# The opening of a gated mixture-of-experts block laid out anew, with later offsets and x loads moved

## The chip, the cores and the metric

The kernel runs on one core of a Trainium2 chip. The metric is the device time of one execution in microseconds (us). The median of three runs before the change is 258.44 us (257.39 to 263.38).

## The reference

x is 32 sequences of 128 positions of 128 features. Every position picks one of 32 context matrices by an index that all sequences share:

```
x = x + tanh(g_xattn) * einsum('bsd,sod->bso', layernorm(x), ctx[itok])
n = layernorm(x)
shared = relu(n @ sW1 + sb1) @ sW2 + sb2
probs  = softmax(n @ router_W + router_b);   keep the three largest of 15
routed = sum over experts e of probs_kept[e] * (relu(n @ eW1[e] + eb1[e]) @ eW2[e] + eb2[e])
x = x + tanh(g_ffn) * (shared + routed)
```

All 15 experts and the shared one (16 "units") are computed for all tokens; gates of experts not chosen are zero.

## The kernel before, in words

The positions are cut into 8 chunks of 16 positions x 32 sequences, 512 tokens. Each chunk c has 16 steps u, one a unit. In step u TensorE does `first(c, u)`: three matmuls of 128x512 into one of four z banks (high and low parts of w1 and x2, L584 to L586), and then `second`, three matmuls of the unit five steps earlier (`LAG = 5`) into the one y bank (L611 to L613). Between them VectorE scales z by the gate (`scale`, L1130) into t, ScalarE makes the high part (`hi_t`, L867), and the low part (`low`) is made by GpSimd (L417) or, for the units in `dve_lo`, by VectorE (L1139). A z bank is free again once its unit is scaled, so TensorE runs at most four units ahead of VectorE.

Everything else of later chunks is fitted into the steps by tables (`AB_1`, `A_2`, `B_USUAL`, ...; `plan(c)`), which give for each engine the step behind which a piece stands. Engines are otherwise in program order and wait on semaphores. For chunk c+3 this is stats1, the layernorm statistics of x (VectorE, L967, step 3 from chunk 2 on) and its rsqrt (GpSimd, step 4, ahead of that step's low part). For chunk c+2: norm1, transpose, cross product with the gathered context (L503, step 4) and its addition, statistics and norm2. For chunk c+1: transpose of x2 (L523), high and low parts, router, logits (step 4), exps, the three largest (step 5), sums and gates (steps 6 and 7, L1077 to L1103), transposes of the gates by TensorE (L560, step 9; in chunk 0 step 12), copies by ScalarE (L818, L822).

The gates must stand on all partitions. They are written to DRAM (`write_gates`) and read back broadcast in five groups, 3.75 MB a chunk (`spread_gates`, L281); a group waits for the scale that last reads its place in the chunk before, the last group for scale 15. In chunk 0 experts 0 to 3 are spread on the chip instead: a matmul by a selector column into one of two PSUM banks in turn (`spread_directly`, L626) and a copy on ScalarE (`copy_spread`, L846).

All DMA is issued by SyncE (SP) in order, but for a few at the start and end: loads, `gather(c)` (16 transfers of 64 KB within SBUF, L264), gates, stores of chunks, and x loads (four transfers of 64 KB, L247). x of chunks 4 to 7 shares its memory with the raw w1 and can only be loaded once this is split.

The opening (0 to some 32 us): the context is transposed, chunk 0's 16 slices are picked and scaled on the chip (L904 ScalarE 4, L1194 VectorE 12), the cross product of chunk 0 runs in halves (`cross_first`), then its norm, transposes, high and low parts (`hi_first`, `lo_first`), `first_two` with the router, and gates of chunk 0. Matmuls on the identity (`keep_awake`, L679) fill waits of TensorE. The offsets (second biases plus w2 times first biases) are 16 matmuls of one or 16 columns (`offsets`, L662, L665); VectorE splits them (L1158), TensorE turns them (L672), and `offsets_of(c)` adds them times the gates to y (L637). Where the code says

```
                    if c == 0 and 11 <= u <= 13:
                        offsets(range(5 * (u - 11), 5 * (u - 10)))
```

this is the step they stand in.

## Time and profile before

| | |
|---|---|
| the profiled execution | 257.55 us |
| its span, first to last instruction | 255.8 us |
| mean granted TensorE clock | 0.981 |
| TensorE matmul busy | 238.1 us (93%) |
| VectorE | 185.1 us (72%) |
| ScalarE | 138.8 us (54%) |
| GpSimd | 165.7 us (65%) |
| DMA, mean | 183 GB/s |

The times below are us from the span's start. "Busy" counts an engine's instructions; two matmuls overlap in the pipeline, so the distance between starts, not the duration, is what a matmul costs. In brackets behind a row stands how long the engine had been idle and what released it. The granted clock is a share of 2.4 GHz: 0.50 is 1.2 GHz.

### The profile page before, as it was taken

How to read it: one execution, taken by the hardware profiler on the slowest of the kernel's cores; microseconds unless marked ns; L12 is line 12 of the kernel's file. 1: busy time of each engine (PE TensorE's matmuls, PEld its weight loads, DVE VectorE, ACT ScalarE, POOL GpSimd, SP SyncE). 2: the span in 40 equal slices, each digit the busy share in tenths (PEclk: the TensorE clock that was granted, in tenths of full speed). 3: DMA queues.
4: the chain of work that ended last, by engine and by line, in shares of the span. 5: the costliest groups of instructions: out<-in, count | busy, mean ns of one | idle time of the engine just before them, and what ended most of it. 6: DMA issues, size and time to landing. Idle time of an engine off the chain costs nothing.

```text
span 255.8 us, 4813 instructions
## 1 busy us (share of the span) xinstructions
PE 238.1 (93%) x1349; PEld 189.7 (74%) x1349; DVE 185.1 (72%) x526; ACT 138.8 (54%) x264; POOL 165.7 (65%) x182
## 2 busy tenths in 40 slices
PE   7777896999989996999999999999999999999992
PEld 7755663788768885878887887788778888887881
DVE  3577489667677865896799778977797688745561
ACT  2265675555663784246844684387527653554431
POOL 2226389945985776559674967587648865797840
PEclk9998897999999999999999999999999999999997
DMA  6993279306975299318931794179306911690101
GB/s 187 287 309 93 81 275 314 104 19 220 335 261 141 78 318 374 92 47 316 375 90 47 269 377 137 33 224 368 127 9 166 424 64 32 215 410 8 41 1 41
DMA packets 30540, 46.73 MB, mean 183 GB/s; under 512 B 4377, under 2 KB 23098, under 8 KB 28466
## 3 DMA queue, kind: packets, MB, share of 16 engines
q1 hardware_dynamic: 29936, 46.17, 54.1%
q10 hardware_dynamic: 578, 0.26, 0.5%
q8 instruction: 11, 0.18, 0.3%
q14 instruction: 15, 0.12, 0.1%
HBM read 36.73 MB, written 2.34 MB: 153 GB/s over the span
## 4 chain that ended last, share of the span: by engine, by line
PE 79%; DVE 6%; POOL 4%; DMA 3%; issue 3%; ACT 2%; SPq 1%; DVEq 0%; POOLq 0%; ACTq 0%
PE z L584 11%; PE y_bank L611 11%; PE y_bank L612 11%; PE y_bank L613 11%; PE z L586 11%; PE z L585 11%; DMA gates_all<-in_ctx 3%; PE att_bank L503 3%; PE flip_bank L467 1%; PE att_bank L560 1%; DVE t_all L1130 1%; PE small_bank L665 1%; PE small_bank L646 1%; POOL t_lo L417 1%; PE small_bank L546 1%
## 5 line engine op out<-in xcount | busy, mean ns | idle before, releaser
L417 POOL TENSOR_TENSOR t_lo<-t_all,t_hi 128x512 fp32r<-128x512 f32 x99 | 129.9, 1324 | 52.3 <-ACT t_hi L867 51.7
L867 ACT ACTIVATE t_hi<-t_all 128x512 fp32r<-128x512 f32 x128 | 78.9, 627 | 76.0 <-DVE t_all L1130 74.7
L1130 DVE SCALAR_TENSOR_TENSOR t_all<-z,neg_b1T,gates_all 128x512 f32<-128x512 f32 x120 | 87.8, 744 | 31.4 <-PE z L586 23.9
L584 PE MATMUL z<-x_hi,w_hi 128*128 128x512 f32 x126 | 53.7, 426 | 0.0
L611 PE MATMUL y_bank<-t_hi,w_hi 128*128 128x512 f32 x128 | 51.2, 400 | 2.4 <-POOL t_lo L417 2.2
L613 PE MATMUL y_bank<-t_lo,w_hi 128*128 128x512 f32 x128 | 51.0, 398 | 0.0
L612 PE MATMUL y_bank<-t_hi,w_lo 128*128 128x512 f32 x128 | 50.9, 398 | 0.0
L586 PE MATMUL z<-x_hi,w_lo 128*128 128x512 f32 x126 | 50.3, 399 | 0.0
L585 PE MATMUL z<-x_lo,w_hi 128*128 128x512 f32 x126 | 50.1, 397 | 0.0
L1139 DVE TENSOR_TENSOR t_lo<-t_all,t_hi 128x512 fp32r<-128x512 f32 x29 | 24.8, 856 | 9.1 <-ACT t_hi L867 9.1
L611 PEld LDWEIGHTS y_bank<-t_hi,w_hi 128*128 128x128 f32 x128 | 24.3, 190 | 8.7 <-ACT t_hi L867 2.6
L613 PEld LDWEIGHTS y_bank<-t_lo,w_hi 128*128 128x128 f32 x128 | 24.2, 189 | 5.7
L584 PEld LDWEIGHTS z<-x_hi,w_hi 128*128 128x128 f32 x126 | 24.2, 192 | 5.7 <-issue 1.2
L612 PEld LDWEIGHTS y_bank<-t_hi,w_lo 128*128 128x128 f32 x128 | 24.3, 190 | 5.6
L586 PEld LDWEIGHTS z<-x_hi,w_lo 128*128 128x128 f32 x126 | 24.0, 191 | 5.7
L585 PEld LDWEIGHTS z<-x_lo,w_hi 128*128 128x128 f32 x126 | 24.3, 193 | 4.0
L770 ACT ACTIVATE xn<-x_sb,shift,rstd 128x128 f32<-128x128 f32 x28 | 12.2, 483 | 5.1 <-POOL shift L398 5.1
L758 ACT ACTIVATE xn<-x_sb,shift,rstd 128x128 f32<-128x128 f32 x28 | 12.1, 482 | 1.6 <-POOL shift L376 1.5
L1043 DVE TENSOR_TENSOR x_lo<-flip_bank,x_hi 128x512 fp32r<-128x512 f32 x7 | 4.8, 690 | 7.6 <-ACT x_hi L799 7.6
L503 PE MATMUL att_bank<-ctx_of_pos,xnT 128*32 128x128 f32 x224 | 7.6, 275 | 2.1 <-issue 2.1
L369 POOL TENSOR_TENSOR rstd<-var_eps,minus_half 128x4 f32<-128x4 f32 x8 | 8.8, 1100 | 0.7
L503 PEld LDWEIGHTS att_bank<-ctx_of_pos,xnT 128*32 128x32 f32 x224 | 5.7, 109 | 4.4 <-issue 3.3
(149 smaller groups left out, 266.3 us busy)
## 6 DMA issues: line engine op xcount, KB each, us to landing
gates_all<-gates_scratch SPq DMA_DIRECT2D x16, 1024.0 KB, 7.2
ctx_of_pos<-ctxT SPq DMA_DIRECT2D x112, 64.0 KB, 3.6
gates_all<-gates_scratch SPq DMA_DIRECT2D x14, 512.0 KB, 4.9
gates_all<-gates_scratch SPq DMA_DIRECT2D x8, 768.0 KB, 8.9
gates_all<-in_ctx SPq DMA_DIRECT2D x4, 512.0 KB, 6.6
x_sb<-in_x SPq DMA_DIRECT2D x30, 64.0 KB, 3.2
out_dram<-out_sb SPq DMA_DIRECT2D x28, 64.0 KB, 1.7
x_sb<-in_L_ffn_eW SPq DMA_DIRECT2D x1, 512.0 KB, 5.3
```

What stands on the lines that cost most here:

```text
L417: pool.tensor_tensor(t_lo[n][:, :], t[n], t_hi[n][:, :].bitcast(F32), ALU.subtract).then_inc(t_lo_made_pool, 1)
L503: mm = nc.tensor.matmul(att_bank[32 * q:32 * q + 32, i * D:(i + 1) * D], xnT[:, i, 32 * q:32 * q + 32], ctx_of_pos[c % 2][:, TILES * q + i ...
L584: nc.tensor.matmul(zu, w1_hi[:, u, :], x2_hi[p][:, :], start=True, stop=False)
L585: nc.tensor.matmul(zu, w1_hi[:, u, :], x2_lo[p][:, :], start=False, stop=False)
L586: nc.tensor.matmul(zu, w1_lo[:, u, :], x2_hi[p][:, :], start=False, stop=True).then_inc(z_done, 1)
L611: nc.tensor.matmul(y_bank[:, :], w2_hi[:, u, :], t_hi[n][:, :], start=c == 0 and u == 0, stop=False)
L612: nc.tensor.matmul(y_bank[:, :], w2_lo[:, u, :], t_hi[n][:, :], start=False, stop=False)
L613: mm = nc.tensor.matmul(y_bank[:, :], w2_hi[:, u, :], t_lo[n][:, :], start=False, stop=ends)
L770: last = nc.scalar.activation(xn2[:, i, :], x_sb[:, c * TILES + i, :], ACT.Identity, bias=shift2[:, i:i + 1], scale=rstd2[:, i:i + 1])
L867: nc.scalar.activation(t_hi[n][:, :], t[n], ACT.Copy).then_inc(t_hi_made, 1)
L1130: nc.vector.scalar_tensor_tensor(t[n], z[u % Z_BANKS][:, :], neg_b1T[:, u:u + 1], gates_all[:, u - 1, :], ALU.max, ALU.mult).then_inc(t_re ...
L1139: nc.vector.tensor_tensor(t_lo[n][:, :], t[n], t_hi[n][:, :].bitcast(F32), ALU.subtract).then_inc(t_lo_made_dve, 1)
```

## The change

- Picks of chunk 0: VectorE takes the first 10 slices, ScalarE 6.
- VectorE's opening: the router split goes ahead of norm_first(0), the bias copies between the two norms, stats1(1) and means1(1) behind the low parts. lo_w1(0), lo_w1(1) on GpSimd go ahead of rsqrt1(1). exps(0), shared_t and hi_t(0, 0) on ScalarE go ahead of norm1(1), and the w2 high parts before them.
- TensorE: other counts and places of fillers (11 ahead of the gates' transposes, 3 behind), the gates transposed ahead of xn(1).
- Four banks for the four spreads; expert 1 is copied by VectorE, the others by ScalarE; VectorE copies the gates for the write to DRAM. Cross product 1 goes to another bank.
- Low part of unit 3 in chunk 0 on VectorE. lo_w2(1), lo_w2(2) there a step earlier.
- Offsets in steps 6 to 9 of chunk 0 in another bank, split at step 10, turned and copied at 11; offsets_of(0) at step 14 of chunk 0; the copy of y(0) waits for the last second.
- SP: write_gates(0) ahead of load_x(2), gather(2) ahead of load_x(3). Chunk 1: all of gather(4) first, store(0) behind four spreads. x of chunks 5, 6 and 7, all loaded at the end of chunk 0's turn before, are loaded one each at the ends of the turns of chunks 1, 2 and 3.

```diff
     def dve_lo(c):
-        return [0, 5] if c == 0 else ...
+        return [0, 3, 5] if c == 0 else ...
...
-        direct_bank = [flip_bank, small_bank]
+        direct_bank = [small_bank, y_bank, att_bank, flip_bank]
...
             gather(1)
+            write_gates(0)
             load_x(sp, 2)
-            write_gates(0)
             sp.wait_ge(ctx_transposed, CTX_BANKS)
             spread_gates(0, range(DIRECT, len(GROUP)))
+            gather(2)
             load_x(sp, 3)
-            gather(2)
...
             for c in range(NCHUNK):
                 if 0 < c and c + 3 < NCHUNK:
-                    gather(c + 3, range(0, POS // 2))
-                if c > 0:
+                    gather(c + 3, range(0, POS if c == 1 else GATHER_FIRST))
+                if c > 1:
                     store(c - 1)
                 if c + 1 < NCHUNK:
                     write_gates(c + 1)
                     spread_gates(c + 1, range(0, len(GROUP) - 1))
-                if c + 3 < NCHUNK:
-                    gather(c + 3, range(POS // 2 if c > 0 else 0, POS))
+                if c == 1:
+                    store(0)
+                if c != 1 and c + 3 < NCHUNK:
+                    gather(c + 3, range(GATHER_FIRST if c > 0 else 0, POS))
                 if c + 1 < NCHUNK:
                     spread_gates(c + 1, range(len(GROUP) - 1, len(GROUP)))
-                if c == 0:
-                    for later in range(X_EARLY + 1, NCHUNK):
-                        load_x(sp, later)
+                if 0 < c and X_EARLY + c < NCHUNK:
+                    load_x(sp, X_EARLY + c)
...
             # GpSimd
+            for n in range(0, 2):
+                lo_w1(n)
             rsqrt1(1)
-            for n in range(0, 4):
+            for n in range(2, 4):
                 lo_w1(n)
...
             # TensorE
-            keep_awake(13, z[3])
-            transpose_first(0)
+            keep_awake(5, z[3])
             pe.wait_ge(biases_loaded, 64)
             nc.tensor.transpose(BIAS_BANK...)
+            keep_awake(7, z[3])
+            transpose_first(0)
...
             first(0, 3)
+            keep_awake(11, y_bank)
+            transpose_gates(0)
             transpose_xn(1)
-            transpose_gates(0)
+            keep_awake(3, y_bank)
+            for e in range(3):
+                spread_directly(e)
             first(0, 4)
-            spread_directly(0)
-            spread_directly(1)
+            spread_directly(3)
             cross(1)
...
-                    if c == 0 and 11 <= u <= 13:
-                        offsets(range(5 * (u - 11), 5 * (u - 10)))
+                    if c == 0 and 6 <= u <= 9:
+                        offsets(range(4 * (u - 6), min(4 * (u - 5), E)))
...
             # ScalarE
-            norm1(1, 0)
-            norm1(1, 1)
+            hi_w2(0, 4)
+            hi_w2(4, 8)
             exps(0)
             shared_t(0)
             hi_t(0, 0)
+            norm1(1, 0)
+            norm1(1, 1)
+            copy_gates(0)
+            copy_spread(0)
             copy_xnT(1)
-            hi_w2(0, 4)
-            copy_gates(0)
-            copy_spread(1)
-            hi_w2(4, 8)
+            copy_spread(2)
+            copy_spread(3)
...
             # VectorE
-            norm_first(0)
-            norm_first(1)
-            stats1(1)
-            means1(1)
             (router split)
+            norm_first(0)
             (bias copies)
+            norm_first(1)
             lo_first(0)
             lo_first(1)
+            stats1(1)
+            means1(1)
             shift_logits(0)
...
             low(0, 0)
+            copy_gates_first()
             lo_w2(0)
+            copy_spread(1)
```

## Rows read from the trace of the kernel before

**Rows 1.** Table of stages: busy us of each engine, granted clock, DMA share, GB/s.

```profile
72.00:98.00 26.00, 26.00 (x160) 21.39 (x159) 19.89 (x60) 16.33 (x33) 18.85 (x21) 1.00 0.66 216
...
104.00:230.00 126.00, 125.92 (x672) 101.31 (x671) 101.15 (x257) 72.28 (x137) 87.66 (x83) 1.00 0.55 191
```

**Rows 2.** Timeline 14 to 33 us: start, duration, engine, line, tiles, count, idle before.

```profile
14.08 1.26 ACT L904 ACTIVATE ctx_of_pos<-ctxT,scales 128x128 f32 x4
...
14.11 2.44 DVE L1194 TENSOR_SCALAR ctx_of_pos<-ctxT,scales 128x128 f32 x12 [0.26 <-DVE ctxT L989]
...
16.96 1.64 PE L679 MATMUL z<-ident 128*128 128x128 f32 x13
...
22.52 0.28 PE L544 MATMUL small_bank<-router_parts,x_hi 128*128 128x32 f32 x1 [0.74 <-DVE x_lo L1015]
...
23.69 0.22 DVE L1056 TENSOR_TENSOR logits<-small_bank,router_bias 128x60 f32<-128x60 f32 x1 [1.22 <-PE small_bank L546]
...
26.84 0.22 DVE L1103 TENSOR_TENSOR gates_tok<-gates_tok 128x60 fp32r<-128x60 f32 x1
...
31.71 1.41 DVE L1130 SCALAR_TENSOR_TENSOR t_all<-z,neg_b1T,gates_all 128x512 f32<-128x512 f32 x2 [1.13 <-ACT gates_all L846]
```

**Rows 3.** Table of short stretches, the clock behind the five busy columns.

```profile
25.00:27.00 2.00, 2.00 (x6) 1.58 (x5) 1.86 (x16) 1.54 (x4) 1.15 (x2) 0.50 0.36 104
...
42.00:43.00 1.00, 1.00 (x4) 0.81 (x3) 1.00 (x3) 0.75 (x2) 0.92 (x2) 0.50 1.13 284
...
98.00:100.00 2.00, 0.82 (x4) 0.34 (x2) 1.74 (x10) 1.18 (x3) 0.99 (x1) 1.00 1.15 369
```

**Rows 4.** Timeline 36 to 51 us, steps 7 to 11 of chunk 0, four engines.

```profile
36.63 0.72 DVE L1130 SCALAR_TENSOR_TENSOR t_all<-z,neg_b1T,gates_all 128x512 f32<-128x512 f32 x1
...
37.36 1.49 POOL L394 TENSOR_TENSOR rstd<-var_eps,minus_half 128x4 f32<-128x4 f32 x1
...
39.96 1.33 DVE L1139 TENSOR_TENSOR t_lo<-t_all,t_hi 128x512 fp32r<-128x512 f32 x1
...
40.89 0.47 PE L611 MATMUL y_bank<-t_hi,w_hi 128*128 128x512 f32 x1 [2.17 <-POOL t_lo L417]
...
41.50 0.71 DVE L1130 SCALAR_TENSOR_TENSOR t_all<-z,neg_b1T,gates_all 128x512 f32<-128x512 f32 x1
...
45.22 0.63 PE L523 MATMUL flip_bank<-ident,xn 128*128 128x128 f32 x4 [0.56 <-ACT xn L770]
...
49.38 1.28 PE L665 MATMUL small_bank<-b1T,w_raw 128*128 128x1 f32 x10
```

**Rows 5.** Timeline of TensorE at chunks 1 and 2, and SP's queue.

```profile
71.56 0.50 PE L637 MATMUL y_bank<-gatesT_parts,off_rows 80*128 80x512 f32 x1 [1.44 <-ACT y_sb L839]
...
72.51 5.53 SPq L247 DMA_DIRECT2D x_sb<-in_x  x12
...
100.89 1.08 PE L503 MATMUL att_bank<-ctx_of_pos,xnT 128*32 128x128 f32 x32 [2.07 <-issue]
```

**Rows 6.** SP's queue at 122; then DMA issues at 123.9, 33.9, 28.0: KB, us to landing.

```profile
122.36 0.64 SPq L281 DMA_DIRECT2D gates_all<-gates_scratch  x1
...
ctx_of_pos<-ctxT SPq DMA_DIRECT2D x1, 64.0 KB, 4.5
...
x_sb<-in_x SPq DMA_DIRECT2D x1, 64.0 KB, 8.5
...
x_sb<-in_x SPq DMA_DIRECT2D x2, 64.0 KB, 2.0
```

**Rows 7.** Timeline of chunks 3 and 4: statistics of x, gates, their transposes.

```profile
125.92 0.86 DVE L967 BATCH_NORM_STATS2 bn<-x_sb 128x6 f32<-128x128 f32 x4
...
134.77 1.40 DVE L1100 CAST gates_tok<-gates_tok 128x60 fp32r<-128x60 f32 x2
...
136.48 0.65 PE L560 MATMUL att_bank<-ident,gates_tok 128*112 128x128 f32 x4
...
152.59 0.86 DVE L967 BATCH_NORM_STATS2 bn<-x_sb 128x6 f32<-128x128 f32 x4
```

More of the change, by code:

```diff
@@ L502, in cross @@
                     for q in range(Q):
-                        mm = nc.tensor.matmul(att_bank[32 * q:32 * q + 32, i * D:(i + 1) * D],
+                        mm = nc.tensor.matmul(cross_bank(c)[32 * q:32 * q + 32, i * D:(i + 1) * D],
                                               xnT[:, i, 32 * q:32 * q + 32], ctx_of_pos[c % 2][:, TILES * q + i, :],
@@ L553, in transpose_gates @@
                 bank = gates_bank(c)
-                if c == 1:
+                if c == 0:
+                    pe.wait_ge(first_added, 1)
+                elif c == 1:
                     pe.wait_ge(xnT_copied, 3)
-                elif 0 < c < LAST:
+                elif c < LAST:
                     pe.wait_ge(x1_ready, c + 1)
@@ L603, in second @@
                 n = u % T_SLOTS
+                if c == 0 and u == 0:
+                    pe.wait_ge(direct_copied_dve, 1)
                 if c == 0 and u in (a for a, b in W2_LO_POOL):
@@ L609, in second @@
                 pe.wait_ge(t_lo_made_dve if on_dve(c, u) else t_lo_made_pool, lo_count(c, u, on_dve(c, u)))
-                ends = c > 0 and u == NE - 1
+                ends = u == NE - 1
                 nc.tensor.matmul(y_bank[:, :], w2_hi[:, u, :], t_hi[n][:, :], start=c == 0 and u == 0, stop=False)
@@ L636, in offsets_of @@
                 pe.wait_ge(gatesT_parts_copied, c + 1)
-                mm = nc.tensor.matmul(y_bank[:, :], off_rows[:, :], gatesT_parts[c % 2][:, :], start=c > 0, stop=c == 0)
-                if c == 0:
-                    mm.then_inc(y_done, 1)
+                nc.tensor.matmul(y_bank[:, :], off_rows[:, :], gatesT_parts[c % 2][:, :], start=c > 0, stop=False)
             def transpose_y(c):
@@ L709, in _ @@
                         first(c, u)
-                    if c == 0 and 11 <= u <= 13:
-                        offsets(range(5 * (u - 11), 5 * (u - 10)))
-                    if c == 0 and u == 5:
-                        second(0, 0)
-                        spread_directly(2)
-                    if c == 0 and u == 6:
-                        spread_directly(3)
                     if c > 0 and u == LAG:
                         offsets_of(c)
-                    if u >= LAG and (c > 0 or u > LAG):
+                    if u >= LAG:
                         second(c, u - LAG)
@@ L722, in _ @@
                         second(c - 1, NE + u - LAG)
-                    if c == 1 and u == LAG - 1:
+                    if c == 0 and u == 14:
                         offsets_of(0)
+                    if c == 0 and 6 <= u <= 9:
+                        offsets(range(4 * (u - 6), min(4 * (u - 5), E)))
                     for f, at_step in plan(c):
@@ L737, in _ @@
                         transpose_y(c - 1)
-                    if c == 1 and u == 0:
+                    if c == 0 and u == 11:
                         transpose_offsets()
@@ L826, in copy_gates @@
                     parts()
-                    whole()
-                    copy_spread(0)
                 else:
@@ L902, in _ @@
             for i in range(TILES):
-                n = TILES * 3 + i
-                nc.scalar.activation(ctx_of_pos[0][:, n, :],
-                                     ctxT[:, bass.ds(at[i], 1), :].rearrange("p a o -> p (a o)"), ACT.Identity,
-                                     scale=scales[:, 0:1]).then_inc(picked_act, 1)
+                for n in range(i, POS, TILES):
+                    if n >= PICK_ACT:
+                        last = nc.scalar.activation(ctx_of_pos[0][:, n, :],
+                                                    ctxT[:, bass.ds(at[n - PICK_ACT], 1), :]
+                                                    .rearrange("p a o -> p (a o)"), ACT.Identity, scale=scales[:, 0:1])
+                last.then_inc(picked_act, 1)
             hi_w1(0, 4)
@@ L930, in _ @@
                         hi_t(c, u)
-                    if c == 0 and u in (1, 2):
-                        copy_spread(u + 1)
                     if c == 0 and u == 2:
@@ L1016, in lo_first, with copy_gates_first, copy_spread @@
                                         ALU.subtract).then_inc(first_lo, 1)
+            def copy_gates_first():
+                dve.wait_ge(gates_transposed, 1)
+                nc.vector.tensor_copy(gatesT[0][3 * BLOCK:GATE_ROWS, :], att_bank[3 * BLOCK:GATE_ROWS, :])\
+                  .then_inc(gatesT_copied, 1)
+            def copy_spread(e):
+                dve.wait_ge(gate_spread_direct, e + 1)
+                nc.vector.tensor_copy(gates_all[:, e, :], direct_bank[e][:, :]).then_inc(direct_copied_dve, 1)
             def add_cross(c):
@@ L1191, in _ @@
             for i in range(TILES):
-                for q in range(3):
-                    n = TILES * q + i
+                for n in range(i, PICK_ACT, TILES):
                     last = nc.vector.tensor_scalar(ctx_of_pos[0][:, n, :],
@@ L1230, in _ @@
                         low(c, u - 1)
-                    if c == 0 and u == 15:
-                        split_offsets()
-                    if c == 1 and u == 2:
-                        copy_offsets()
                     if c == 0 and u == 4:
                         lo_w1(0)
-                    if c == 0 and u == 7:
+                    if c == 0 and u == 6:
                         lo_w2(1)
-                    if c == 0 and u == 9:
+                    if c == 0 and u == 8:
                         lo_w2(2)
+                    if c == 0 and u == 10:
+                        split_offsets()
+                    if c == 0 and u == 11:
+                        copy_offsets()
                     for f, at in plan(c):
```

84 lines of the change are left out of this document (42 added, 42 removed).

## The prediction

> **What bounds it now.** I read the table of stages first [rows 1]. From 104 to 230 us TensorE is busy 125.92 of 126 us, and from 72 to 98 us 26 of 26, at full clock: nothing off TensorE gains time there. It loses time in the opening, at 70 us and at 98 us, so I then read the timelines of those places. In [rows 2], the picks of context slices on VectorE (12 in 2.44 us) and ScalarE (4 in 1.26 us), the low parts of x2, and the first gates stand one behind the other; from 24.1 to 27.6 us full-width matmuls start 0.43 us apart (0.23 at full clock), the clock being 0.50 [rows 3]. In [rows 4], TensorE waits 2.17 us for the low part of expert 3 on GpSimd, which had a rsqrt (L394, from 37.36) ahead of it; the clock then falls to 0.50 [rows 3]. It waits for norm2 of chunk 1 until 45.22. The offsets of the second bias run in three groups of five in steps 11 to 13, while TensorE is full. Later two waits are left: 1.44 us for the copy of y(0), and 2.07 us ahead of the cross product of chunk 4, whose gather stood behind 12 x loads (5.53 us of SP's queue), a store and a spread [rows 5].
>
> **The opening, in order.** *Picks.* VectorE does 10 at 0.203 us (2.44/12) and ScalarE 6 at 0.31 (1.26/4): ends 16.1 and 15.95 where it was 16.55: -0.4. *First x2.* VectorE's router split and bias copies move into its waits for rstd (0.50 and 0.40 us idle), chunk 1's statistics (1.2 us) go behind the low parts. They then end 0.41 us after the second high part (20.99 - 0.4 = 20.6), at 21.0 and not 22.47: -1.5. The w1 low parts come ahead of rsqrt1(1), so the wait of 0.54 us for them goes. *Gates.* From logits to gates takes 23.69 to 27.06 = 3.37 us [rows 2], unchanged, so gates at 25.6. With 1.1 us of router only, where it was 2.5, I take the clock as full: 10 full-width matmuls x 0.235 from 22.2 end at 24.5; 11 fillers x 0.107 (1.64/13 with their latency [rows 2]) fill the wait, which costs nothing. If the clock falls as before they end at 26.5 and the fillers, which are a fixed number and take twice as long, push the transposes to 28: 2 us lost. Then norm1(1) on ScalarE (1.65 us) ends at 26.6, the parts copy 27.1, spreads at 27.4, 27.65, 27.9 and 28.9, their copies 0.60 us each on ScalarE, one on VectorE. The first scale starts at 28.7 (31.71 before: -3.0). The wait of experts 3 and 4 for copies ending at 35.05 and 36.07 goes: scale(4) at about 33 (36.63 [rows 4]: -3.6). *VectorE after that.* Low(3) is new on it (0.69 us, as low(0) took), but no longer behind GpSimd's rsqrt. lo_w2(1), 0.76 us, moves ahead of scale(7), about balanced by the 0.65 us that low(5) took longer (1.33) than low(0) (0.69) beside GpSimd. Scale(7) ends near 39.2 (42.15: -2.9), and norm2's second half and the transposes of x2(1) follow 3.0 us later: 42.3 for 45.22, -2.9.
>
> *Offsets.* The 16 small matmuls cost the same in steps 6 to 9 but TensorE is not the bound there: it finishes step 9 near 39.1 and waits 3 us for norm2. They are free; without that cover, they would cost the 3.5 us they cost before. But the wait is longer than the 2.17 us after which the clock fell, so I let it fall again, for about 3 us of the transposes, first(10), second(5) and router: +1.0. Step 11 then starts at 46.3 (48.19: -1.9). In steps 11 to 13, 1.46 + 1.03 + 1.04 = 3.5 us of offsets go [rows 4], but gates(1) on VectorE now ends last (5.7 us from logits to gates, L1100 alone 1.38 of it beside GpSimd): some 1.2 of it comes back as a wait. Chunk 1 starts at -4.2. There y's copy no longer waits for the bias matmul (0.24), and GpSimd's chain into norm1(3), which holds the copy on ScalarE, starts 0.7 us earlier because split_offsets and its surroundings leave step 15: -0.9. **Opening: -5.1.** Ends: -2, if clock and gates go badly; -7, if neither costs anything. I take -5.1 as the sum of steps that have rows.
>
> *SP.* write_gates(0) goes ahead of load_x(2): written at 27 for 30.98, and the spreads start near 29.3 for 32.58; expert 4's gates land 4.5 us later, at 33.8, ahead of scale(5) at 34.7. Gather(2) follows earlier, lands near 44 and is wanted near 51. Gather(3) lands 2 us ahead of cross(3). In chunk 1 store(0) goes behind the spreads: no wait, its buffer is wanted two chunks on. Gather(4) now stands whole ahead of write_gates(2): the wait of 2.07 us goes. **-2.1**; ends 0 and -2.1.
>
> **x 5 to 7.** This is the costly part. stats1(c+3) stands at step 3 on VectorE. load_x(6) comes behind the last spread of chunk 3, which waits for scale 15 of chunk 2: that spread is issued at 122.36 to 123.0, so the four loads go out at 123.0 to 124.95 (0.49 us each). A 64 KB transfer issued there landed 4.5 us later (3.9 at 151; 8.5 behind three spreads at 34; 2.0 on a quiet queue) [rows 6]: the last lands near 128.7. VectorE wants it at 125.92 [rows 7]: it waits 2.8 us, at least 1.0 on a quiet queue. The cover is thin: between there and gates(4), VectorE idles 0.16 and 0.48 us, and TensorE transposes the gates at 136.48, at once when they are ready (136.42). So 2.8 - 0.64 = +2.1 in chunk 3. In chunk 4 the loads go out at 150.33 to 152.3, land near 155.2, are wanted at 152.59: 2.6 - 0.5 = +1.9. In chunk 2 the SP comes earlier, since store(0) no longer holds write_gates(2) (85.2 for 87.41): last spread behind scale 15 at 91.4, loads 92.1 to 94.05, landed near 98.5, wanted at 96.54. VectorE has 3.4 us idle there, of which 2.07 goes with the wait at cross(4): +0.6. **+4.6**; ends +0.4 (transfers at 2.0 us) and +7.5 (no slack helps). Behind VectorE's wait stand scale(4), the logits and gates, and GpSimd's rsqrt1 with its low(4); z banks and the lag of five steps cover those, not the gates.
> That loads wait their turn behind queued spreads is also what the Trainium skill says (DMA: Bandwidth & Descriptors, Queues, rings and completion order): descriptors of a ring are consumed in order, though completion isn't FIFO. The trace agrees: 8.5 us against 2.0. Strict order of landing would put x 6 behind the spread's 130.8 (122.36 + 8.4) and make that wait 5 us; the gather's 4.5 us stands against it, and I use that.
> The 1.40 us of the two casts L1100, otherwise 0.29, beside GpSimd's t_lo of 1.29 [rows 7] are kept in chunk 3, since both follow the same late scale. The Trainium skill (SBUF — State Buffer, Who interferes with whom) has an exclusive lock on a shared port here, by issue order: were the order to turn, chunk 3's +2.1 would be +1.0. The trace bears the lock out; which comes first afterwards it can't tell.
>
> **Sum.** -5.1 - 2.1 + 4.6 = -2.6. The profiled execution took 257.55 us around a span of 255.8, so 253.2 of span and 255.0 us; it lies 0.9 below the median of 258.44.
>
> **Rivals.** (A) As summed, 255.0 (252.5 to 257.5): 0.48. (B) The x loads land in time or the slack swallows them, as for 12 loads in chunk 1, which no one waited for: 257.55 - 7.2 = 250.4: 0.24. For it, only chunk 2, where VectorE had room; against it, the order of issue in [rows 6, 7]. (C) The re-laid opening doesn't do what it should: clock low under the fillers, gates(1) late: -2 - 2.1 + 4.6 = +0.5, 258.1: 0.17. For it: clock rows of before; against: router-only time less than half. (D) Slower: the waits for x at gates(3) to gates(5) are at the upper end, 7.5 us together, and each is over the 2.17 us after which the clock fell; one fall costs 7 matmuls x 0.2 = 1.4. So +7.5 + 4.2 - 5.1 - 2.1 = +4.5: 262.1, slower than before. It decides where x lands over 3 us after VectorE wants it. Against it: 2.07 us of idling at 98.8 kept the clock at 1.00 [rows 3]. 0.07. Something unseen: 0.04.
>
> **Numbers.** About 2% (5.2 us of 258.44) is what a measurement tells from no change: faster is below 253.3. From B 0.21, from A its low tenth 0.11: faster 0.32. Slower (above 263.6) from D and the unseen 0.05. Range 250.0 to 259.0: it takes in A, C and most of B.
>
> **What would show it.** Right: the router starts near 21; transposes of gates(0) near 25.7; no clock below 1.00 from 24 to 28; TensorE idle 2 to 3 us ahead of the transposes of x2(1); VectorE idle 1 to 3 us ahead of bn_stats of x in chunks 2, 3 and 4 on a DMA, and TensorE idle before the gate transposes of chunks 3 and 4; no idle before cross(4). Wrong: no wait on x, or the wait at gates(1) over 2 us, or half clock after the fillers.

## The result, and the profile after

The changed kernel takes 267.19 us (median of four runs, 266.34 to 268.80). The kernel before, run beside it, takes 259.57. An execution can fall into a faster or a slower state: medians here and below are of all runs, ratios and their intervals of runs in the faster state alone. The ratio is 1.033, 95% interval 1.022 to 1.044: slower. The forecast was 255.0, range 250 to 259, with a chance of 0.05 for slower. It was wrong in sign and size. The profiled execution of the changed kernel took 266.34 us around a span of 264.5. Against the 255.8 of before that is +8.7, and this difference is what has to be explained.

The page of the changed kernel, the rows for TensorE and its clock in 40 slices and the chain that ended last:

```profile
PE   7788998599799997699969999699999999999992
...
PEclk9999999999999999799997999889999999999998
...
PE 46%; DVE 17%; DMA 11%; POOL 9%; issue 7%; SPq 5%; ACT 3%; DVEq 0%; POOLq 0%; ACTq 0%
DMA x_sb<-in_x 8%; PE y_bank L624 6%; PE y_bank L625 6%; PE y_bank L626 6%; PE z L595 6%; PE z L597 6%; PE z L596 6%; POOL t_lo L424 6%; DVE t_all L1143 4%; DMA gates_all<-in_ctx 3%; SPq L252 2%; SPq L269 2%; PE att_bank L571 1%; DVE bn L971 1%; DVE t_lo L1152 1%
```

Read the last two lines first. The loads of x head the chain by line, with 8% of the span, and TensorE holds only 46%. The digits show where. A slice is 6.6 us, and from slice 16 on TensorE has three dents, in 16 and 17, in 21 and in 26. The clock has its own right behind them, in 17, in 22, and in 26 and 27. From 104 us on TensorE was full before [rows 1].

**What the opening gave.** TensorE's timeline at its landmarks:

```profile
21.03 0.18 PE L553 MATMUL small_bank<-router_parts,x_hi 128*128 128x32 f32 x1
...
24.25 1.36 PE L690 MATMUL y_bank<-ident 128*128 128x128 f32 x11
26.27 0.65 PE L571 MATMUL att_bank<-ident,gates_tok 128*112 128x128 f32 x4 [0.65 <-DVE gates_tok L1116]
...
42.62 0.63 PE L534 MATMUL flip_bank<-ident,xn 128*128 128x128 f32 x4 [0.78 <-ACT xn L780]
...
48.91 0.63 PE L476 MATMUL flip_bank<-ident,xn 128*128 128x128 f32 x4 [1.69 <-ACT xn L768]
...
52.12 0.65 PE L571 MATMUL flip_bank<-ident,gates_tok 128*112 128x128 f32 x4 [1.10 <-DVE gates_tok L1116]
...
68.01 0.50 PE L649 MATMUL y_bank<-gatesT_parts,off_rows 80*128 80x512 f32 x1 [1.48 <-ACT y_sb L842]
...
95.20 1.08 PE L514 MATMUL att_bank<-ctx_of_pos,xnT 128*32 128x128 f32 x32
```

The router starts at 21.03 where it started at 22.52 [rows 2]. The eleven fillers run at full speed, and the stretch from 24 to 28 has the clock at 1.00. The norm of chunk 1 comes at 42.62 for 45.22 [rows 4]. The cross product of chunk 4 at 95.20 has no idle time in its bracket, and started at 100.89 behind 2.07 before [rows 5]. Up to there the change has won 5.69 us: 2.07 of the wait and 3.6 of the opening.

**Where it was lost.** VectorE's statistics of x for chunks 5, 6 and 7, and TensorE's transposes of the gates that follow each:

```profile
98.72 0.87 DVE L971 BATCH_NORM_STATS2 bn<-x_sb 128x6 f32<-128x128 f32 x4 [5.80 <-DMA x_sb<-in_x]
...
129.37 0.87 DVE L971 BATCH_NORM_STATS2 bn<-x_sb 128x6 f32<-128x128 f32 x4 [4.01 <-DMA x_sb<-in_x]
...
160.39 0.87 DVE L971 BATCH_NORM_STATS2 bn<-x_sb 128x6 f32<-128x128 f32 x4 [4.37 <-DMA x_sb<-in_x]
```

```profile
108.66 1.03 PE L571 MATMUL att_bank<-ident,gates_tok 128*112 128x128 f32 x4 [2.62 <-DVE gates_tok L1116]
...
139.31 0.96 PE L571 MATMUL att_bank<-ident,gates_tok 128*112 128x128 f32 x4 [2.48 <-DVE gates_tok L1116]
...
170.33 1.10 PE L571 MATMUL att_bank<-ident,gates_tok 128*112 128x128 f32 x4 [2.62 <-DVE gates_tok L1116]
...
198.43 0.65 PE L571 MATMUL att_bank<-ident,gates_tok 128*112 128x128 f32 x4
```

In the kernel before, these transposes had no idle time ahead of them and came every 26.6 us, TensorE's own period: 109.82, 136.48 [rows 7], 163.10, 189.68. Now the distances are 30.65, 31.02 and 28.10. The first line of each group shows the mechanism: VectorE idles 4 to 6 us for the transfer, all that is queued behind it on VectorE comes late, the gates among it, and TensorE stands. The four transposes then take 1.03 us, not 0.65: the clock has dropped.

SP's queue around the load of chunk 6, and the landing of a load of chunk 5 issued at 88.3, one of chunk 6 at 121.7 and one of chunk 7 at 153.4 (KB, us from issue to landing):

```profile
120.95 0.67 SPq L286 DMA_DIRECT2D gates_all<-gates_scratch  x1
121.67 1.94 SPq L252 DMA_DIRECT2D x_sb<-in_x  x4
```

```profile
x_sb<-in_x SPq DMA_DIRECT2D x1, 64.0 KB, 8.5
...
x_sb<-in_x SPq DMA_DIRECT2D x1, 64.0 KB, 5.6
...
x_sb<-in_x SPq DMA_DIRECT2D x1, 64.0 KB, 4.6
```

The forecast had the loads behind the last spread, as they are, and gave each 4.5 us to land, from a gather transfer of the same size [rows 6].

### The profile page after: what moved, and what is told of

Read it like the earlier page. It is cut to its first block, busy times and chain, and to the rows that moved or that the text cites. A ratio compares the mean times of both kernels' runs of the same rounds, so it can differ in the third digit from the quotient of the medians.

```text
span 264.5 us, 4843 instructions
## 1 busy us (share of the span) xinstructions
PE 240.9 (91%) x1362; PEld 192.5 (73%) x1362; DVE 187.1 (71%) x527; ACT 139.2 (53%) x264; POOL 164.0 (62%) x181
## 4 chain that ended last, share of the span: by engine, by line
PE 46%; DVE 17%; DMA 11%; POOL 9%; issue 7%; SPq 5%; ACT 3%; DVEq 0%; POOLq 0%; ACTq 0%
DMA x_sb<-in_x 8%; PE y_bank L624 6%; PE y_bank L625 6%; PE y_bank L626 6%; PE z L595 6%; PE z L597 6%; PE z L596 6%; POOL t_lo L424 6%; DVE t_all L1143 4%; DMA gates_all<-in_ctx 3%; SPq L252 2%; SPq L269 2%; PE att_bank L571 1%; DVE bn L971 1%; DVE t_lo L1152 1%
## 5 line engine op out<-in xcount | busy, mean ns | idle before, releaser
L424 POOL TENSOR_TENSOR t_lo<-t_all,t_hi 128x512 fp32r<-128x512 f32 x98 | 128.5, 1322 | 51.7 <-ACT t_hi L868 50.5
L1152 DVE TENSOR_TENSOR t_lo<-t_all,t_hi 128x512 fp32r<-128x512 f32 x30 | 26.0, 867 | 5.0 <-ACT t_hi L868 5.0
L971 DVE BATCH_NORM_STATS2 bn<-x_sb 128x6 f32<-128x128 f32 x32 | 6.9, 278 | 16.7 <-DMA x_sb<-in_x 16.7
L373 POOL TENSOR_SCALAR var_eps<-mean_var 128x4 f32<-128x4 f32 x8 | 1.8, 227 | 24.3 <-DVE mean_var L978 24.2
L571 PE MATMUL att_bank<-ident,gates_tok 128*112 128x128 f32 x28 | 5.6, 335 | 8.4 <-DVE gates_tok L1116 8.4
L571 PEld LDWEIGHTS att_bank<-ident,gates_tok 128*112 128x112 f32 x28 | 3.6, 154 | 10.7 <-DVE gates_tok L1116 10.4
```

Of the source, the lines that this page charges most:

```text
L424: pool.tensor_tensor(t_lo[n][:, :], t[n], t_hi[n][:, :].bitcast(F32), ALU.subtract).then_inc(t_lo_made_pool, 1)
L1152: nc.vector.tensor_tensor(t_lo[n][:, :], t[n], t_hi[n][:, :].bitcast(F32), ALU.subtract).then_inc(t_lo_made_dve, 1)
```

## The experiments

Each ratio is to runs of the kernel before on the same chip. Experiments 1 to 4 ran on one chip, 5 to 8 on a second, 9 to 11 on a third, so medians of different groups compare only roughly. For brevity "late x" is the x loads as the change has them.

**1. Only the x loads put back** to where they were before the change, at the end of SP's turn of chunk 0.

```diff
-                if 0 < c and X_EARLY + c < NCHUNK:
-                    load_x(sp, X_EARLY + c)
+                if c == 0:
+                    for later in range(X_EARLY + 1, NCHUNK):
+                        load_x(sp, later)
```

> The changed kernel, but x of chunks 5, 6 and 7 is loaded at the end of chunk 0's turn, as before the change. Theory (the late x loads cost the time): VectorE's waits for x of 5.80, 4.01 and 4.37 us go, and with them 14.2 us of TensorE's time between cross(4) and cross(7): 266.3 - 14.2 = 252.1 us. The 12 loads take 5.5 us of SP's queue ahead of gather(4), so the gates of chunk 2 are written 4 us later and I expect 2 to 3 us of that as a wait in chunk 2: 254 to 255. Rival (the opening or the moved gather does the harm): 265 to 267, no x waits, the loss at the same chunks.

258.01 us (253.96 to 259.29, ten runs), ratio 0.992 (0.986 to 0.997). Four of the ten runs lie from 253.96 to 256.40, where they were expected, and six from 257.85 to 259.29, which the one trace does not explain. In the profiled execution, the fastest (span 252.1), no wait on x is left, and the transposes of the gates stand 26.6 us apart (106.25, 132.84, 159.44, 186.03). So late x is the whole loss behind chunk 4's cross product. But that cross product now starts at 97.30, 2.10 later than in the changed kernel, behind a new stop of TensorE. Its own row puts this down to "issue", but VectorE's row ahead of it shows the cause:

```profile
92.83 0.75 DVE L1144 SCALAR_TENSOR_TENSOR t_all<-z,neg_b1T,gates_all 128x512 f32<-128x512 f32 x1 [5.42 <-DMA gates_all<-gates_scratch]
...
94.28 0.25 PE L554 MATMUL small_bank<-router_parts,x_hi 128*128 128x32 f32 x1 [2.15 <-issue]
```

VectorE waits 5.42 us for the broadcast gates of chunk 2. The low part of x2 follows this scale on VectorE at 93.50, and the router, which reads it, starts at 94.28. SP writes those gates at 86.54 here and at 81.64 in the changed kernel: the twelve loads hold SP's queue for 5.5 us [rows 5], and chunk 1's gather and the gates stand behind them. Moving the x loads thus had a reason, and the price was in where they went.

**2. Each x load one turn earlier:** chunk 5's at the end of turn 0, chunk 6's at the end of turn 1, chunk 7's at the end of turn 2. This kernel is called kernel 2 below.

```diff
-                if 0 < c and X_EARLY + c < NCHUNK:
-                    load_x(sp, X_EARLY + c)
+                if X_EARLY + 1 + c < NCHUNK:
+                    load_x(sp, X_EARLY + 1 + c)
```

> The changed kernel, but each of the three x loads one turn of SP earlier: chunk 5 in the turn of chunk 0, 6 in that of 1, 7 in that of 2. Theory: no wait for x, write_gates(2) at most 1 us later, so 266.3 - 14.2 = 252.1 us (251 to 253), faster than before by some 2%. Rival (the queue behind the spreads is full wherever the loads stand): as the changed kernel, 264 to 267, with x waits moved.

251.62 us (251.44 to 251.97), ratio 0.971 (0.963 to 0.980): this beats both kernels, and the profiled execution's span is 250.2. Its chain, and its transposes of the gates:

```profile
PE 78%; DVE 8%; DMA 4%; issue 2%; POOL 2%; ACT 2%; SPq 1%; DVEq 0%; ACTq 0%; POOLq 0%
```

```profile
104.34 0.65 PE L571 MATMUL att_bank<-ident,gates_tok 128*112 128x128 f32 x4
...
130.94 0.65 PE L571 MATMUL att_bank<-ident,gates_tok 128*112 128x128 f32 x4
...
157.54 0.65 PE L571 MATMUL att_bank<-ident,gates_tok 128*112 128x128 f32 x4
...
184.14 0.65 PE L571 MATMUL att_bank<-ident,gates_tok 128*112 128x128 f32 x4
```

TensorE has the chain again (78% for 46%), no x is waited for behind the opening, and no bracket stands behind the transposes. Since only the place of 12 transfers differs from the changed kernel, these rows are the ruler for its loss. The transposes of the changed kernel stand 4.32, 8.37, 12.79 and 14.29 us behind them, and the spans differ by 14.3. So the loss came in four parts: **4.32, 4.05, 4.42 and 1.50**.

**3. The kernel before, with late x alone** (the same lines, applied to it).

```diff
-                if c == 0:
-                    for later in range(X_EARLY + 1, NCHUNK):
-                        load_x(sp, later)
+                if 0 < c and X_EARLY + c < NCHUNK:
+                    load_x(sp, X_EARLY + c)
```

> The kernel before with only the x loads of chunks 5 to 7 moved to the ends of the turns of chunks 1 to 3. Theory: the loss belongs to this move alone. Chunks 3 and 4 lose 4.1 us each as in the changed kernel; in chunk 2 x 5 stands behind the second half of gather(4) as well, goes out at 97.5 to 99.4 and lands near 106, 9 us late, of which 6 reach TensorE: 257.6 + 14 = 271.7 us (269 to 274). Rival (the loss needs the re-laid opening): 257 to 259.

276.60 us (273.46 to 278.79), ratio 1.071 (1.059 to 1.082), above the 269 to 274 expected; only the profiled execution, the fastest, lies within. The same waits stand in it, without anything of the re-laid opening:

```profile
107.16 0.87 DVE L966 BATCH_NORM_STATS2 bn<-x_sb 128x6 f32<-128x128 f32 x4 [8.93 <-DMA x_sb<-in_x]
...
138.08 0.87 DVE L966 BATCH_NORM_STATS2 bn<-x_sb 128x6 f32<-128x128 f32 x4 [4.58 <-DMA x_sb<-in_x]
```

```profile
102.88 1.93 PE L502 MATMUL att_bank<-ctx_of_pos,xnT 128*32 128x128 f32 x32 [2.38 <-issue]
...
117.10 1.10 PE L559 MATMUL att_bank<-ident,gates_tok 128*112 128x128 f32 x4 [2.62 <-DVE gates_tok L1102]
...
148.03 1.10 PE L559 MATMUL att_bank<-ident,gates_tok 128*112 128x128 f32 x4 [2.62 <-DVE gates_tok L1102]
```

The span is 15.9 us longer than before (271.7 for 255.8). Of this, 2.0 are there at chunk 4's cross product already (102.88 for 100.89), 1.7 of them from chunk 0 (73.25 for 71.56 at the matmul behind the copy of y(0)). The other 13.9 are about what late x costs the changed kernel, 14.3. The wait of 2.38 before chunk 4's cross product is still there, though the twelve loads no longer stand ahead of its gather. I had named them first among what that gather stood behind. The store and the order of gather and gates are what is left, and only the SP part as a whole (experiment 7) was seen to remove it.

**4. Does the clock cost anything?** In the changed kernel the clock is at half behind the stops: 0.50 from 110 to 112 and from 140 to 142 us, 0.66 from 170 to 175. Here 22 matmuls on the identity stand ahead of the gates' transposes of chunks 3, 4 and 5.

```diff
                 bank = gates_bank(c)
+                if 3 <= c <= 5:
+                    pe.wait_ge(x1_ready, c + 1)
+                    keep_awake(22, bank)
+                pe.wait_ge(gates_done, c + 1)
```

> The changed kernel with 22 transposes of the identity into the gates' bank, behind the wait for x1 and ahead of the wait for the gates of chunks 3, 4 and 5, where TensorE idles 2.62, 2.48 and 2.62 us. The x waits stay. Theory (each idle stretch is followed by half clock, at some 1.4 us): no clock below 1.00 behind them, 266.3 - 4.2 = 262.1 us. Rival (VectorE and not TensorE is the bound there, so the clock costs nothing): 266 to 267.

268.51 us (265.83 to 270.09), ratio 1.030 (1.016 to 1.045), which can't be told from the changed kernel's. The x waits are longer here (8.57, 5.26 and 5.32 us), and a stop of 4.76 us at 103.91, ahead of the fillers, brings the clock to 0.50 until 108. From 110 us on the table of stretches (core time, busy us of five engines, clock, DMA share, GB/s) shows it held at 1.00, and the transposes show what that was worth:

```profile
170.00:175.00 5.00, 4.54 (x32) 3.65 (x31) 4.86 (x13) 1.26 (x2) 3.83 (x3) 1.00 0.00 0
```

```profile
143.23 0.65 PE L574 MATMUL att_bank<-ident,gates_tok 128*112 128x128 f32 x4 [0.23 <-DVE gates_tok L1119]
...
174.68 0.65 PE L574 MATMUL att_bank<-ident,gates_tok 128*112 128x128 f32 x4 [0.24 <-DVE gates_tok L1119]
...
201.32 0.65 PE L574 MATMUL att_bank<-ident,gates_tok 128*112 128x128 f32 x4
```

From the gates of chunk 3 (transposed at 112.94) to those of chunk 4 it takes 30.29 us, where the changed kernel took 30.65, and on to those of chunk 5 31.45, where it took 31.02. From there to the next it is 26.64, where the changed kernel took 28.10. So a fall inside the stretch of late x costs at most 0.4 us, and the last fall, with no late x behind it, costs 28.10 - 26.64 = 1.46 us. That is the fourth part of the loss. In experiment 3 the third stop, of 1.71 us, was followed by full clock (four transposes in 0.65 us), and the next distance there is 26.60. What runs at 31 us, then, isn't TensorE but a loop around it, and its three links can be added up from the changed kernel's rows. From the transposes at 108.66 to SP's x loads at 121.67 it takes 13.01 us: the gates are copied, written and spread four times, then half a gather and the last spread are issued. The last spread goes out 0.04 us behind the gather's last issue (120.91), so it is SP's queue that holds the loads there. From the loads to VectorE's statistics at 129.37 it is 7.70, and from these to the next transposes at 139.31 it is 9.94. The sum is 30.65. For the next turn it is 14.10 + 6.98 + 9.94 = 31.02. A wait on x in one chunk makes the gates late, and late gates make the next x late.

**5. Is the landing late because the loads stand in SP's queue behind spreads?** The x loads are issued by ScalarE at the end of its turn, from its own queue.

```diff
-                if 0 < c and X_EARLY + c < NCHUNK:
-                    load_x(sp, X_EARLY + c)
...
+                    if u == NE - 1 and 0 < c and X_EARLY + c < NCHUNK:
+                        load_x(act, X_EARLY + c)
```

> The changed kernel, but the three late x loads are issued by ScalarE behind its last high part of chunks 1, 2 and 3 (0.45 us each, 12 in all) instead of by SP behind the last spread: nearly the same moment, another queue. Theory A (the loads queue behind the spreads in SP's own rings): they land 2 to 3 us after their issue, as on a quiet queue, VectorE's waits for x fall from 5.80, 4.01, 4.37 to at most 1 us: 252 to 254 us. Theory B (the 16 engines' bandwidth is taken, whoever issues): landing 8.5 and 5.5 us after issue as before, waits of 4 to 6 us, 265 to 268 us.

260.25 us (258.53 to 262.17, ten runs), ratio 0.999 (0.995 to 1.004). ScalarE's queue and VectorE's waits:

```profile
87.97 1.90 ACTq L252 DMA_DIRECT2D x_sb<-in_x  x4
...
117.89 2.40 ACTq L252 DMA_DIRECT2D x_sb<-in_x  x4
...
148.04 3.07 ACTq L252 DMA_DIRECT2D x_sb<-in_x  x4
```

```profile
96.79 0.87 DVE L971 BATCH_NORM_STATS2 bn<-x_sb 128x6 f32<-128x128 f32 x4 [2.29 <-DMA x_sb<-in_x]
...
125.41 0.88 DVE L971 BATCH_NORM_STATS2 bn<-x_sb 128x6 f32<-128x128 f32 x4 [0.47 <-DMA x_sb<-in_x]
...
156.45 0.88 DVE L971 BATCH_NORM_STATS2 bn<-x_sb 128x6 f32<-128x128 f32 x4 [0.71 <-DMA x_sb<-in_x]
```

From the first issue to the statistics it takes 8.82, 7.52 and 8.41 us. The changed kernel took 10.44, 7.70 and 6.98. One transfer lands 6.9, 5.5 and 5.4 us after its issue (medians of four), where it took 8.4, 5.5 and 4.6. A queue of its own saves 1.5 in the first case and nothing in the others, although the loads now go out 0.7 to 1.4 us ahead of SP's last spread. In chunks 3 and 4 the waits are short for two other reasons. Counted from the gates' transposes before them, the loads go out 1.9 and 2.9 us earlier, and VectorE comes to the statistics 1.5 and 2.1 us later. So theory A fails on the landing, and theory B on the waits and the time. That the landing is slow from either queue points to what both share: the spreads, 3.75 MB a chunk on the same 16 engines, are what is in flight. The Trainium skill (DMA: Bandwidth & Descriptors, Queues, rings and completion order) says that SP and ScalarE each have one ring on each of the same 16 engines, and that an engine takes turns between rings packet by packet. The runs agree as far as they go: 5.4 to 6.9 us a transfer from the other queue, against 2.0 on a quiet one [rows 6].

ScalarE pays for it: its four issues take up to 3.07 us, its high part of x2 comes late, and TensorE waits 3.3 us for that in two places. The gates stand 30.14 and 30.84 us apart although x is hardly waited for. How these divide between ScalarE's queue and the rest I have not separated.

**6. Are the offsets in steps 6 to 9 free?** Kernel 2, with the one-column matmuls of 14 of the 15 experts' offsets left out.

```diff
-                for e in es:
+                for e in es[-1:]:
```

> The kernel of e2 (x loads one turn earlier) with 14 of the 15 one-column matmuls of the offsets left out (second biases of the experts wrong, nothing else), in steps 6 to 9 of chunk 0. Theory (free there, TensorE waits for norm2 of chunk 1 behind them): 251.6 us, within 0.5; the wait ahead of the transposes of x2(1) grows from 0.78 to some 4 us and may cost up to 1 us by a fall of the clock. Rival (TensorE is the bound in steps 6 to 9 too): their 3.3 us come off, 248.3 us.

253.02 us (252.61 to 253.61), ratio 0.974 (0.968 to 0.981). Kernel 2 took 251.62 on another chip, with a ratio of 0.971. Less work, and no time saved: the median is 1.4 us higher, the profiled span 1.0 (251.2 for 250.2). TensorE ahead of the norm of chunk 1, and the matmuls behind it:

```profile
42.30 1.09 PE L534 MATMUL flip_bank<-ident,xn 128*128 128x128 f32 x4 [3.24 <-ACT xn L780]
...
43.61 0.63 PE L596 MATMUL z<-x_lo,w_hi 128*128 128x512 f32 x1
44.04 0.63 PE L597 MATMUL z<-x_hi,w_lo 128*128 128x512 f32 x1
```

The starts are 0.43 us apart, not 0.23: the wait of 3.24 us is followed by half clock. In the changed kernel, where the offsets fill it but for 0.78, the clock stays at 1.00. In these executions the offsets are not only hidden, they are the filler. The 3.3 us of the rival are excluded.

**7. The SP part alone on the kernel before:** whole gather of chunk 4 first, store(0) behind the spreads, x one turn earlier than in the change.

```diff
-                    gather(c + 3, range(0, POS // 2))
-                if c > 0:
+                    gather(c + 3, range(0, POS if c == 1 else POS // 2))
+                if c > 1:
...
+                if c == 1:
+                    store(0)
+                if c != 1 and c + 3 < NCHUNK:
...
-                if c == 0:
-                    for later in range(X_EARLY + 1, NCHUNK):
-                        load_x(sp, later)
+                if X_EARLY + 1 + c < NCHUNK:
+                    load_x(sp, X_EARLY + 1 + c)
```

> The kernel before with SP's part of the change alone: gather(4) whole at the start of chunk 1's turn, store(0) behind the four spreads, and the x loads one turn earlier than in the change. Theory: it removes the wait of 2.07 us ahead of cross(4) and adds none: 257.6 - 2.1 = 255.5 us in the state of the profiled run, ratio 0.992. So the opening alone is worth the other 3.5 us of the 5.6 that the span of e2 lies below that before. Rival (the wait at cross(4) only moves on): as before, ratio 1.00.

256.56 us (253.50 to 258.67), ratio 0.979 (0.970 to 0.988). TensorE at the cross products of chunks 4 and 5:

```profile
101.54 1.08 PE L504 MATMUL att_bank<-ctx_of_pos,xnT 128*32 128x128 f32 x32
...
128.50 1.08 PE L504 MATMUL att_bank<-ctx_of_pos,xnT 128*32 128x128 f32 x32 [0.30 <-issue]
```

The wait of 2.07 is gone and one of 0.30 is new, for a part worth some 1.8 us by the waits. The profiled run is this kernel's slowest and was 2.80 us late already at the matmul behind the copy of y(0) (74.36 for 71.56), so the row's own time, 0.65 later than before, is no measure. The distance is: from there to chunk 4's cross product it is 27.18 us, where it was 29.33 before, 2.15 less, and 27.19 in the changed kernel. The ratio says more, some 5.5 us (3.1 to 7.9), but it rests on two runs, 253.50 and 255.02. Where the rest of that gain comes from is open.

**8. The new wait of 1.69 us taken out.** Kernel 2, with norm1(2) one step earlier and norm1(3) one step later on ScalarE.

```diff
-    A_2 = dict(... norm1=9, ...)
+    A_2 = dict(... norm1=8, ...)
...
-    A_3 = dict(... norm1=3, ...)
+    A_3 = dict(... norm1=4, ...)
```

> The kernel of e2 with two entries of the tables moved: norm1 of chunk 2 a step earlier (8 for 9), so that its second half stands ahead of exps(1) on ScalarE, and norm1 of chunk 3 a step later (4 for 3), behind the copy of y(0). Theory (the waits of 1.67 us at xn(2) and 1.49 us at offsets_of(1) are ScalarE's order): the first becomes 0.3 to 0.8 us of gain, as gates(1) on VectorE end last behind it, the second 1.0: 250.0 us. Rival (other work takes their place): 251.6.

251.97 us (251.28 to 252.96), ratio 0.971 (0.964 to 0.978): kernel 2, on another chip, has the same ratio. The profiled execution, the fastest here, is 0.7 us shorter than kernel 2's (span 249.5 for 250.2), not the 1.6 of the theory. The waits for norm1 are gone or shorter (y's copy 0.48 for 1.49), but the next row shows where the time went:

```profile
51.99 0.65 PE L571 MATMUL flip_bank<-ident,gates_tok 128*112 128x128 f32 x4 [2.61 <-DVE gates_tok L1116]
```

TensorE waits 2.61 us for gates(1), where it waited 1.07. In chunk 0 the gates of chunk 1 are the bound by then. Taking a stall away ahead of them mostly moves it to them.

**9. The loop broken by the place in SP's queue.** The changed kernel, with x of chunks 6 and 7 ahead of the second half of the gather. Chunk 5's stays.

```diff
+                if 1 < c and X_EARLY + c < NCHUNK:
+                    load_x(sp, X_EARLY + c)
                 if c != 1 and c + 3 < NCHUNK:
...
-                if 0 < c and X_EARLY + c < NCHUNK:
+                if c == 1:
                     load_x(sp, X_EARLY + c)
```

> The changed kernel, but in the turns of chunks 2 and 3 the x load stands behind the four spreads and ahead of the second half of the gather and the last spread; chunk 5's stays where the change has it. x 6 and 7 then go out some 6 us earlier (5.1 us of gather and 0.7 us of spread), behind 2.75 MB instead of 4.25 MB. Theory (a loop from gates through SP's queue and the 16 engines to x, its statistics and the next gates sets the period of 30.7 and 31.0 us): the period falls to TensorE's 26.6 us, x waits of chunks 3 and 4 vanish, chunk 2's stays: 266.3 - 8.3 = 258.0 us. Rival (the loads land last whatever stands behind them): waits of over 2 us stay, 263 to 266.

259.51 us (258.44 to 261.94, ten runs), ratio 1.002 (0.998 to 1.007). VectorE's statistics:

```profile
99.10 0.87 DVE L973 BATCH_NORM_STATS2 bn<-x_sb 128x6 f32<-128x128 f32 x4 [6.57 <-DMA x_sb<-in_x]
...
126.15 0.87 DVE L973 BATCH_NORM_STATS2 bn<-x_sb 128x6 f32<-128x128 f32 x4 [0.94 <-DMA x_sb<-in_x]
...
153.90 0.87 DVE L973 BATCH_NORM_STATS2 bn<-x_sb 128x6 f32<-128x128 f32 x4 [1.15 <-DMA x_sb<-in_x]
```

The landing got longer still (10.8 us from issue to statistics, as the loads now follow three or four fresh spreads), but the loads go out some 6 us earlier (chunk 6's at 115.35 for 121.67). With the last link at 9.94 the loop is some 27.0 and 27.3 us long (6.30 + 10.80 + 9.94 and 6.31 + 11.00 + 9.94), for 30.65 and 31.02: near TensorE's 26.6, not below it, and no idle time stands ahead of the gates' transposes of chunks 4 and 5. The gates stand 27.54, 27.63 and 26.60 us apart. Of the changed kernel's 14.3 us, 6.7 are left: 4.7 from chunk 5's wait, which was not touched, and about 1 in each of the next two chunks, where the cross products wait 0.86 and 0.98. These waits end about when the gathers behind the x loads land (in the first, issued until 123.9 and some 3.9 us to land, for a start at 127.63). The rival's 263 to 266 are excluded; the 258.0 expected had left these two waits out.

**10. Low part of unit 3 back to GpSimd**, in kernel 2.

```diff
-        return [0, 3, 5] if c == 0 else ...
+        return [0, 5] if c == 0 else ...
```

> The kernel of e2 with the low part of unit 3 of chunk 0 on GpSimd again. From its rows: GpSimd would make it from 36.15 to 37.4 behind the rsqrt, and second(0, 3) starts at 38.1, so nothing waits; VectorE has 0.65 us less ahead of scale(7), which norm2 and the transposes of x2(1) hang on. Theory (low(3) on VectorE is on the path): 251.0 us, 0.6 less. Rival (it was needed as in the kernel before, where TensorE waited 2.17 us for it): 252.5 to 253.5.

252.62 us (252.25 to 253.67), ratio 0.975 (0.969 to 0.981), for kernel 2's 251.62 and 0.971 on another chip: not the 0.6 us less of the theory. Nor did TensorE wait for the low part, as the rival has it. The wait ahead of x2(1) is 1.27 us for 0.78, and the cross product of chunk 4 starts at 95.63 for 95.40. Where the low part stands hardly matters once the rsqrt and the copies are out of its way.

**11. The 14 fillers around the gates of chunk 0 left out**, in kernel 2.

```diff
-            keep_awake(11, y_bank)
...
-            keep_awake(3, y_bank)
```

> The kernel of e2 without the 11 and 3 transposes of the identity around the transposes of gates(0). TensorE then idles from 24.3 to 26.3 us. Theory (the fillers hold the clock): the clock falls behind it as it did in the kernel before, spreads, first(4) and cross(1) take some 1.5 us more: 252.5 to 253.1 us. Rival (2.0 us of idling keep the clock, as 2.07 us did at cross(4) of the kernel before): 251.6 us.

253.96 us (251.75 to 255.70), ratio 0.976 (0.965 to 0.986). TensorE's timeline:

```profile
26.33 0.65 PE L571 MATMUL att_bank<-ident,gates_tok 128*112 128x128 f32 x4 [1.84 <-DVE gates_tok L1114]
...
28.76 0.39 PE L596 MATMUL z<-x_lo,w_hi 128*128 128x512 f32 x1
28.99 0.40 PE L597 MATMUL z<-x_hi,w_lo 128*128 128x512 f32 x1
```

TensorE idles 1.84 us, and the matmuls behind start 0.23 apart: in this execution the clock stayed up without the fillers, and the first cross product came at 29.89 (29.82 in the changed kernel). The runs spread over 4 us, kernel 2's over 0.5, and chunk 4's cross product is 1.3 us later than kernel 2's (96.68 for 95.40), part of it a wait of 0.77 put down to issue. Whether the fillers steady the kernel in other executions is not settled by this.

## Why the prediction was wrong

By its own steps, over the profiled executions: forecast -5.1 - 2.1 + 4.6 = -2.6, measured -3.6 - 2.07 + 14.3 = +8.6 (spans: +8.7).

**The step that failed is the size of the x term, +4.6 for +14.3.** Its mechanism held in every link: loads behind the last spread, VectorE idle ahead of the statistics on a DMA, gates late, TensorE idle at their transposes. Three quantities in it, by the ruler of experiment 2:

- *Landing.* I took 4.5 us from the gather transfer behind the spread [rows 6], and for the last of four loads 5.7 to 6.4 from the first issue. Measured were 10.44, 7.70 and 6.98. In chunk 2 this alone is 10.44 - 6.4 = 4.0 more, in chunk 3 7.70 - 5.7 = 2.0, in chunk 4 6.98 - 4.9 = 2.1. Together 8.1 of the missing 9.7; 1.5 are the last clock fall. I had the row with 8.5 us (an x load behind three spreads) in the same group and chose the row that was near in time over the row that was the same transfer, from DRAM, behind the same traffic. In the changed kernel the first gather transfer behind the loads again lands sooner than they do, in 6.8, 3.9 and 3.1 us for their 8.5, 5.6 and 4.6.
- *Slack.* This part was nearly right. In chunk 2 the forecast had 3.4 - 2.07 = 1.3 us, and a wait of 5.80 made the gates 4.32 late. In chunks 3 and 4 waits of 4.01 and 4.37 cost 4.05 and 4.42, as if no slack were left. But VectorE had come to the statistics 0.6 later behind the transposes before than in kernel 2 (16.70 and 16.71 for 16.10), so that the wait shows 0.6 less than the loads were late, and from the statistics to the next transposes it took 0.56 less (9.94 for 10.50). The 1.40 us that the forecast kept for the two casts were 0.29 in the changed kernel, and the operation behind them took 1.26 for 0.22: that delay moved on by one operation. That each chunk pays anew was in the sum. What I didn't see is that the three terms are one loop, as experiment 4 adds it up, which an earlier place in SP's queue shortens.
- *The clock.* The sum had none here, and rival D had 1.4 for each of three falls. The three falls came, in the profiled execution. Experiment 4 shows the first two to be nearly free (at most 0.4 us each), as TensorE then waits for the loop anyway, and the last one to cost 1.46.

**Rival D was the case that happened**, the only one clearly slower, at 262.1 and with 0.07. Its deciding point, x landing over 3 us after VectorE wants it, was passed in all three chunks (5.80, 4.01, 4.37), and its upper end of 7.5 us of waits was in truth 12.8 before the clock. I held it down with the thought that 2.07 us of idling had kept the clock, which says nothing on the landing. The upper end of 7.5 had itself been built from the low landing figure. With 8.5 for 4.5 the term would have been 4.6 + 3 x 4.0 = 16.6, and the measured 14.3 lies between.

**The opening, -5.1 for -3.6.** Right: the picks, the router at 21.0 (21.03), no half clock from 24 to 28, the fillers free, transposes of gates(0) near 25.7 (26.27), scale(4) near 33 (33.62), scale(7) ending near 39.2 (it starts at 39.04 and ends near 39.7), x2(1) at 42.3 (42.62). Experiment 6 bears out that the offsets cost nothing there. Missed:

- TensorE finishes step 9 near 41.9, not 39.1, since the offsets fill the wait. It idles 0.78 us, not 3, the clock stays at 1.00 and step 11 starts at 45.60, not 46.3. This was a gain of 0.7 on the forecast.
- A wait of 1.69 us at 48.91 is new. Norm1(2)'s second half stands behind exps(1) on ScalarE, and ScalarE idled 1.81 us for that; I had not read ScalarE's order at the earlier step 11. With the 1.10 at gates(1) (forecast 1.2) it makes chunk 1 start at 58.26, 3.24 earlier and not 4.2.
- The wait for y's copy stays at 1.48, forecast some 0.5 (1.44 - 0.9). The copy stands behind norm1(3) on ScalarE (66.60 to 67.38), and that behind GpSimd's shift at 66.37. Work that left step 15 had not been what held it.

**SP's part, -2.1, was right**: the wait before chunk 4's cross product is gone, in the changed kernel and in experiment 7. Experiment 3 shows that the twelve x loads were not enough of its cause to remove it by themselves.

## What to carry to other kernels

When a load is moved to just before its use, price its landing from the same kind of transfer under the same traffic, and take the slowest such row for the upper bound. Then ask whether what the late load delays also gates its next issue: if it does, each turn costs the loop's length less the period, again in every turn, and issuing one turn ahead is the remedy, here the step from a ratio of 1.033 to one of 0.971. Small work moved into a stall of TensorE can be worth more than its own time, where it keeps the clock for what follows, as in the profiled execution of experiment 6.

## What the runs showed of the hardware

- A 64 KB load from DRAM landed 8.5, 5.6 and 4.6 us after its issue behind broadcast reads of 1 MB that themselves took 9.4, 7.2 and 8.1, and 2.0 on a quiet queue. From another queue it took 6.9, 5.5 and 5.4. That the spreads' traffic is the cause is argued from experiments 5 and 9; a run without spreads was not made.
- Whether a stop of TensorE costs the clock is not decided by its length alone. A wait of 2.62 us for the gates of chunk 3 was followed by half clock (1.2 GHz) in the changed kernel and by full clock (2.4 GHz) in experiment 9, at the same place:

```profile
109.05 0.65 PE L573 MATMUL att_bank<-ident,gates_tok 128*112 128x128 f32 x4 [2.62 <-DVE gates_tok L1118]
```

Four transposes take 0.65 us here and took 1.03 there. The 2.61 us of experiment 8 kept the clock too. The 2.17 us of [rows 4] and the 2.48 of the changed kernel lost it.
- The wait on x of chunk 5 differs between kernels with the same queue order: 5.80, 6.57 and 8.57 us in the changed kernel and in experiments 9 and 4. Little of this is the landing, which took 10.44, 10.78 and 11.30 us from the first issue. In experiment 4 SP issued the loads 2.3 us later (90.56 for 88.28), as the gather ahead of them took longer. A forecast in this traffic needs room for both, here some 3 us.
